# Norms ahead of the queries on ScalarE, K masked after the scores' first pass, and a LayerNorm's gain and bias folded into copies and a bias

## The chip, the cores and the metric

The kernel runs on one core of a Trainium2 chip. A core has five engines that work through programs of their own and meet only at semaphores: TensorE (PE in the profile: matmuls and transposes), VectorE (DVE), ScalarE (ACT), GpSimd (POOL) and SyncE (SP, which here only issues DMAs). Each works strictly in order, so an instruction that waits holds up all behind it. Working memory is SBUF, 128 partitions wide; TensorE writes into PSUM, which has few banks, so that a bank must be read before it is written again. The metric is the time of one execution in microseconds (us), as a median over several runs.

## What is computed

Tokens are 64 x 64 rows of 128 values: 4096 tokens, 32 tiles of 128. There are three parts:

```python
x = x + xattn(layernorm(x), ctx)        # 64 sequences of 64, 16 heads of 8, scores with a decay by distance
src = layernorm(x)                      # x1 below
y = _ln(src + selfattn(src), ln1_g, ln1_b)     # over the 64 sequences, across the other axis
logits = y @ gate_w.T + gate_b          # top 2 of 8 experts
h_e = relu(y @ w1[e].T + b1[e]) @ w2[e].T + b2[e]
out = x + _ln(y + sum(combine_e * h_e), ln2_g, ln2_b)
```

`_ln` normalises (subtracts the mean, divides by the deviation), multiplies by a gain and adds a shift. The gain and shift that the change is about are `ln1_g` and `ln1_b`, 128 values each, one for each feature.

## The kernel before

It runs in stages. **Phase 0** (cross attention) and **phase 1** (self attention) each go over 32 tiles in one software pipeline: `run_attention(phase, step)` calls `step(k, phase)` on every engine, and in step k each engine does its part for tiles at different depths: projections for tile k+2, scores for tile k, softmax and transposes for k-1, values for k-2, output projection for k-3, the norm after it for k-4 and k-5, in phase 1 also the gate (k-6, k-7) and the routing (k-10 to k-13). A step is therefore the unit of time, and the order of the lines in `step` is the order of the work on an engine.

The names that matter, with their lines before the change:

- ScalarE: `probt` (L376) copies the transposed probabilities out of PSUM, `ot_sb` (L390), `tok_t` (L396) and `xt` (L402) are small transposed copies, L408 is the exponential, `q_sb` (L418, two halves) and `vb` (L425, two) are queries and values, L436 normalises the input (`xn`), L442 the attention's result (`res`; semaphore `y_ready`).
- VectorE: `kx` (L723) adds K's bias and masks K into four copies; L746 (phase 0, scores plus decay) or L748 (phase 1, maximum) is the first pass over the scores `ps_s`; L772 or L775 is the second; L754 makes the shift of the norm from GpSimd's `rs_b`.
- GpSimd: L500 and L502 make 1/deviation for two tiles at a time, in odd steps only; L551 subtracts the maximum in phase 0; L526 and L528 split the experts' weights in two parts; L518 and L520 multiply by `ln1_g` and add `ln1_b` in phase 1; L543 scatters a token's row to its expert's region of `packed`, twice for each tile.
- SyncE: in its step k it waits for `y_ready` of tile k-5 (phase 0), stores that tile, and only behind that issues the loads of expert weights (L285) and of a slice of the experts' bias `b1_wide` (L286).

At the end of phase 0 the result is handed to phase 1 by DMA (L246); TensorE runs meaningless matmuls (`keep_warm`, L922) where it would be idle. After phase 1 the scatters go on until all tokens lie in `packed`. Then the **expert stage** takes 72 tiles of packed rows: transpose (L1086), `x_hi` and `x_lo` (L463, L845: the value in two parts), three matmuls with `w1` (L1095 to L1097), bias (L853), relu, matmuls with `w2`, and a scatter of the result by GpSimd (L563), whose places are computed in L876. Results and places lie in rings of four: L876 for tile 4 waits until the scatter of tile 0 has landed. The **combine stage** adds the two results of a token to its row in `x_all` and applies the second norm.

## Time and profile before

| | us |
|---|---|
| median of 3 runs | 701.08 (700.53 to 703.06) |
| the profiled execution, its time | 697.44 |
| its span, first to last instruction | 695.5 |
| phase 0, first scores to scores of tile 31 | 24.7 to 181.7 |
| change of phases, to the first scores of phase 1 | 181.7 to 212.7 |
| phase 1, to about the scores of tile 31 | 212.7 to 394 |
| rest of the routing and scatters, to the first expert transpose | 394 to 451.6 |
| expert stage | 451.6 to 640 |
| combine stage | 640 to 695.5 |
| busy: PE, DVE, ACT, POOL | 524.0, 493.9, 360.3, 360.6 |

The engines' shares over the whole span say little here, because every stage has another limit: a stage is read by its own busy times, and by which wait ends last in one of its steps.

### The profile page before, as it was taken

To read this page: it belongs to the slowest core of one execution; us is meant where nothing else is said; L and a number is where in the kernel's file an instruction comes from. 1 tells how busy PE (TensorE), PEld (TensorE's weight loads), DVE (VectorE), ACT (ScalarE), POOL (GpSimd) and SP (SyncE) were. 2 spreads that over 40 slices of the span, in tenths; PEclk is the share of its full clock that TensorE was granted. 3 is DMA by queue.
4 is the path that set the end of the run, shared out by engine and by line. 5 is a ranking of instruction groups with operands and counts; after the bars stand their busy time and mean duration, and the time that the engine had idled before them with its cause. 6 is when DMAs were issued, how large, how long until landed. Compare 5 with 4: busy or idle time off the path is not lost.

```text
span 695.5 us, 18968 instructions
## 1 busy us (share of the span) xinstructions
PE 524.0 (75%) x6144; PEld 440.2 (63%) x6145; DVE 493.9 (71%) x1424; ACT 360.3 (52%) x818; POOL 360.6 (52%) x494
## 2 busy tenths in 40 slices
PE   6799888888779899898888851099899889895000
PEld 6677677676667677777667641087788778784000
DVE  1488888787715778778677736377787788775885
ACT  1488888888615788857566530033333333331221
POOL 2268888887720032656555777623433333333564
PEclk9999999999989999989798855589999999998555
DMA  4712223232210000001100116211111111112542
GB/s 146 167 37 64 76 77 85 72 86 73 79 37 2 1 19 14 28 29 36 32 30 30 36 46 167 78 42 51 56 53 49 53 54 53 49 57 70 150 106 60
DMA packets 60663, 42.65 MB, mean 61 GB/s; under 512 B 7472, under 2 KB 56624, under 8 KB 60592
## 3 DMA queue, kind: packets, MB, share of 16 engines
q1 hardware_dynamic: 54204, 31.23, 17.0%
q0 software_dynamic: 4352, 8.95, 3.9%
q10 hardware_dynamic: 2036, 1.52, 0.7%
q8 instruction: 44, 0.72, 0.4%
q14 instruction: 27, 0.22, 0.1%
HBM read 23.28 MB, written 14.20 MB: 54 GB/s over the span
## 4 chain that ended last, share of the span: by engine, by line
PE 52%; DVE 14%; POOL 13%; issue 8%; ACT 8%; DMA 3%; ACTq 1%; DVEq 0%; SPq 0%; POOLq 0%
PE ps_s L940 7%; PE ps_o L1017 6%; POOL packed L543 5%; PE ps_pt L1105 4%; PE ps_pt L1034 4%; ACT probt L376 4%; DVE prob L775 3%; PE ps_s L1095 3%; PE ps_y L1121 3%; PE ps_in L1030 3%; PE ps_o L1121 3%; PE ps_s L1096 2%; PE ps_s L1097 2%; DVE x_all L902 2%; PE ps_o L922 2%
## 5 line engine op out<-in xcount | busy, mean ns | idle before, releaser
L563 POOL DMA_INDIRECT results<-probt,xs_place x72 | 68.9, 957 | 121.1 <-DVE probt L880 117.3
L723 DVE SCALAR_TENSOR_TENSOR kx<-ps_qk,columns,shapes 128x512 f32<-128x512 f32 x64 | 48.0, 751 | 76.6 <-PE ps_qk L989 66.8
L940 PE MATMUL ps_s<-kx,q_sb 64*64 64x256 f32 x1024 | 72.7, 400 | 20.0 <-DVE prob L775 19.7
L1017 PE MATMUL ps_o<-vb,probt 128*64 128x18 f32 x2048 | 75.2, 217 | 16.3 <-ACT probt L376 15.7
L1034 PE MATMUL ps_pt<-shapes,prob 128*128 128x128 f32 x512 | 81.7, 286 | 3.3 <-ACT prob L408 3.1
L1017 PEld LDWEIGHTS ps_o<-vb,probt 128*64 128x64 f32 x2048 | 68.9, 144 | 23.6 <-ACT probt L376 20.8
L551 POOL TENSOR_TENSOR prob<-prob,neg_max 128x1024 f32<-128x1024 f32 x32 | 60.8, 1901 | 34.9 <-DVE neg_max L772 34.7
L469 ACT ACTIVATE h_hi<-ps_pt 128x512 fp32r<-128x512 f32 x72 | 43.0, 597 | 67.6 <-PE ps_pt L1105 67.6
L543 POOL DMA_INDIRECT packed<-x_all,slot_u x64 | 66.0, 1032 | 21.4 <-issue 14.1
L418 ACT ACTIVATE q_sb<-ps_in,bias_q,shapes 128x128 f32<-128x128 f32 x128 | 51.6, 453 | 40.7 <-PE ps_in L1030 40.7
L376 ACT ACTIVATE probt<-ps_pt 128x1024 f32<-128x1024 f32 x64 | 65.5, 1023 | 10.4 <-PE ps_pt L1034 9.1
L408 ACT ACTIVATE prob<-prob 128x1024 f32<-128x1024 f32 x64 | 68.2, 1065 | 3.3 <-POOL prob L551 3.1
L1034 PEld LDWEIGHTS ps_pt<-shapes,prob 128*128 128x128 f32 x512 | 62.0, 147 | 6.5 <-ACT prob L408 4.3
L940 PEld LDWEIGHTS ps_s<-kx,q_sb 64*64 64x64 f32 x1024 | 35.7, 136 | 39.2 <-issue 24.7
L463 ACT ACTIVATE x_hi<-ps_in 128x128 fp32r<-128x128 f32 x72 | 20.0, 277 | 72.9 <-PE ps_in L1086 72.9
L858 DVE SCALAR_TENSOR_TENSOR h_lo<-ps_pt,h_hi 128x512 fp32r<-128x512 f32 x72 | 49.5, 688 | 6.1 <-ACT h_hi L469 4.4
L1086 PE MATMUL ps_in<-shapes,xs 128*128 128x128 f32 x72 | 21.1, 293 | 40.5 <-DMA xs<-packed 23.8
L853 DVE TENSOR_TENSOR probt<-ps_s,b_wide 128x512 f32<-128x512 f32 x72 | 49.2, 683 | 1.8 <-PE ps_s L1097 1.6
L845 DVE TENSOR_TENSOR x_lo<-ps_in,x_hi 128x128 fp32r<-128x128 f32 x72 | 20.3, 282 | 39.7 <-issue 27.9
L518 POOL TENSOR_TENSOR res<-res,rows 128x128 f32<-128x128 f32 x32 | 14.6, 456 | 61.2 <-ACT res L442 61.0
L1105 PE MATMUL ps_pt<-shapes,probt 128*128 128x128 f32 x288 | 43.5, 274 | 0.0
L1105 PEld LDWEIGHTS ps_pt<-shapes,probt 128*128 128x128 f32 x288 | 36.1, 141 | 10.0 <-issue 0.2
(153 smaller groups left out, 1404.3 us busy)
## 6 DMA issues: line engine op xcount, KB each, us to landing
xs<-packed SPq DMA_DIRECT2D x72, 64.5 KB, 1.8
w_given<-in_expert_w SPq DMA_DIRECT2D x32, 128.0 KB, 2.2
ctx_in<-in_ctx SPq DMA_DIRECT2D x32, 64.0 KB, 2.9
b_wide<-in_b SPq DMA_DIRECT2D x32, 64.0 KB, 3.2
scratch<-res SPq DMA_DIRECT2D x32, 64.0 KB, 2.3
x_all<-x_all SPq DMA_DIRECT2D x32, 64.0 KB, 1.8
src_all<-scratch SPq DMA_DIRECT2D x8, 256.0 KB, 7.3
prob<-results SPq DMA_DIRECT2D x8, 256.0 KB, 3.8
```

Source lines behind the costliest of these rows:

```text
L376: nc.scalar.activation(probt[:, p % 2, :, :].rearrange("p h q -> p (h q)"), ps_pt[:, :], ACT.Copy).then_inc(att["pt_ready"], 1)
L408: nc.scalar.activation(a, a, ACT.Exp, scale=1.0 / ROOT).then_inc(att["probs_ready"], 1)
L418: line = nc.scalar.activation(q_sb[:, p % 4, half, :], ps_in[:, P:2 * P], ACT.Identity, bias=bias_q[:, phase, half:half + 1], scale=mask_q ...
L543: nc.gpsimd.indirect_dma_start(out=packed, out_offset=bass.IndirectOffsetOnAxis(ap=slot_u[:, c, q:q + 1], axis=0), in_=x_all[:, q, c, :], ...
L551: nc.gpsimd.tensor_tensor(a, a, neg_max[:, p % 2, :].unsqueeze(2).broadcast_to([P, H, S]), ALU.add).then_inc(att["shifted"], 1)
L563: nc.gpsimd.indirect_dma_start(out=results, out_offset=bass.IndirectOffsetOnAxis(ap=xs_place[:, kp % 4, :], axis=0), in_=y_sb[:, kp % 4, : ...
L853: v.tensor_tensor(h_sb[:, kp % 2, :], ps_s[:, F * (kp % 2):F * (kp % 2 + 1)], b1_wide[:, e, :], ALU.add).then_inc(moe["hb_ready"], 1)
L858: v.scalar_tensor_tensor(out=h_lo[:, kp % 2, :], in0=ps_pt[:, F * (kp % 2):F * (kp % 2 + 1)], scalar=0.0, in1=h_hi[:, kp % 2, :].bitcast(F ...
L940: m = nc.tensor.matmul(ps_s[q, 256 * c:256 * c + 256], q_sb[rows_of, p % 4, half, q], kx[rows_of, p % 3, :, q], start=True, stop=True)
L1017: m = nc.tensor.matmul(ps_o[64 * b:64 * b + 64, h * VW:(h + 1) * VW], probt[:, p % 2, h, 64 * b:64 * b + 64], vb[:, p % V_RING, b, h, :, : ...
L1034: m = nc.tensor.transpose(ps_pt[:, h * P:(h + 1) * P], prob[:, p % 2, 2 * h:2 * h + 2, :], ident[:, :])
L1105: m = nc.tensor.transpose(ps_pt[:, F * (kp % 2) + c * P:F * (kp % 2) + (c + 1) * P], h_sb[:, kp % 2, c * P:(c + 1) * P], ident[:, :])
```

## The change

1. ScalarE, `step`: the two norms (`xn`, and the norm of the attention's result) stand after the exponential and ahead of `q_sb` and `vb`, where they stood behind them. The second is done one step later (tile k-6, not k-5).
2. VectorE, `step`: `kx` stands behind the scores' first pass. The norm's shift (L754) is made for tile k-5, one step later. GpSimd still makes its factor for k-4.
3. Phase 1 writes the normalised row without `ln1_g` and `ln1_b` straight to `x_all`, from ScalarE; L518 and L520 of GpSimd are gone. Gate, routing and scatter move one step back (k-7, k-8, k-14), and there is one more step.
4. The gain and shift go into the copies instead: `tok_t` and `x_hi` are copied with a scale (and a bias) from `ln1_col`, `x_lo` takes the scale, and `ln1_b @ w1[e]` is added to the experts' bias: 24 matmuls and 8 additions in steps 32 to 35, at the end of phase 0, in place of 18 of the 30 turns of `keep_warm` there.
5. `x_all`, which the combine stage needs with gain and shift, gets them from GpSimd in 8 operations of 128 x 1024, between its last scatter of phase 1 and its first scatter of the expert stage.

```diff
+                    nc.scalar.activation(tok_t[:, p % 2, :], ps_y[:, P:2 * P], ACT.Identity, bias=ln1_col[:, 1:2], scale=ln1_col[:, 0:1]).then_inc(att["tok_ready"], 1)
...
+                p = k + 4
+                if phase == 0 and live(p, phase):
+                    rs = rs_a[:, p // 2 % 2, p % 2, :]
+                    act.wait_ge(att["x_shift"], p // 2 + 1)
+                    if p >= 2:
+                        act.wait_ge(att["in_done"], p - 1)
+                    nc.scalar.activation(xn[:, p % 2, :], x_all[:, p, 0, 0:D], ACT.Identity, bias=rs[:, 2:3], scale=rs[:, 1:2]).then_inc(att["xn_ready"], 1)
+
+                p = k - 6
+                if live(p, phase):
+                    rs = rs_b[:, p // 2 % 2, p % 2, :]
+                    act.wait_ge(att["y_shift"], p // 2 + 1)
+                    z = x_all[:, p - NT, 0, 0:D] if phase else res[:, p % 4, 1, :]
+                    nc.scalar.activation(z, res[:, p % 4, 0, :], ACT.Identity, bias=rs[:, 2:3], scale=rs[:, 1:2]).then_inc(att["y_ready"], 1)
...
+                    nc.scalar.activation(x_hi[:, kp % 2, :], ps_in[:, 0:P], ACT.Identity, bias=ln1_col[:, 2:3], scale=ln1_col[:, 0:1]).then_inc(moe["xhi_ready"], 1)
...
-                p = k - 5
-                if phase == 1 and live(p, phase):
-                    q, z, zn = p - NT, res[:, p % 4, 0, :], res[:, p % 4, 1, :]
-                    pool.wait_ge(att["y_norm"], q + 1)
-                    nc.gpsimd.tensor_tensor(z, zn, ln1[:, 0, :], ALU.mult).then_inc(att["y_gain"], 1)
-                    pool.wait_ge(att["y_gain"], q + 1)
-                    nc.gpsimd.tensor_tensor(x_all[:, q, 0, 0:D], z, ln1[:, 1, :], ALU.add).then_inc(att["y_ready"], 1)
-
...
+            for n in range(4):
+                pool.wait_ge(packed_out[n], 2 * 16 * NT // 4)
+            for n in range(4):
+                x = x_all[:, 8 * n:8 * n + 8, 0, 0:D]
+                nc.gpsimd.tensor_tensor(x, x, ln1[:, 0:1, :].broadcast_to([P, 8, D]), ALU.mult).then_inc(moe["x_gain"], 1)
+                pool.wait_ge(moe["x_gain"], n + 1)
+                nc.gpsimd.tensor_tensor(x, x, ln1[:, 1:2, :].broadcast_to([P, 8, D]), ALU.add).then_inc(moe["x_beta"], 1)
...
+                k -= 1
...
-                p = k + 2
-                if live(p, phase):
-                    dve.wait_ge(att["k_done"], p + 1)
-                    if p >= 3:
-                        dve.wait_ge(att["scores_done"], p - 2)
-                    nc.vector.scalar_tensor_tensor(
-                        out=kx[:, p % 3, :, :], in0=ps_qk[:, 0:P].unsqueeze(1).broadcast_to([P, G4, P]),
-                        scalar=bias_qk[:, phase, 1:2], in1=mask_k[:, :].unsqueeze(2).broadcast_to([P, G4, P]),
-                        op0=ALU.add, op1=ALU.mult).then_inc(att["kx_ready"], 1)
...
                         nc.vector.tensor_reduce(high, sc, AX.X, ALU.max, negate=True).then_inc(att["max_ready"], 1)
 
-                p3 = k - 4
+                p2 = k + 2
+                if live(p2, phase):
+                    dve.wait_ge(att["k_done"], p2 + 1)
+                    if p2 >= 3:
+                        dve.wait_ge(att["scores_done"], p2 - 2)
+                    nc.vector.scalar_tensor_tensor(
+                        out=kx[:, p2 % 3, :, :], in0=ps_qk[:, 0:P].unsqueeze(1).broadcast_to([P, G4, P]),
+                        scalar=bias_qk[:, phase, 1:2], in1=mask_k[:, :].unsqueeze(2).broadcast_to([P, G4, P]),
+                        op0=ALU.add, op1=ALU.mult).then_inc(att["kx_ready"], 1)
...
+                p3 = k - 5
                 if p3 % 2 and live(p3, phase):
                     rs = rs_b[:, p3 // 2 % 2, :, :]
                     dve.wait_ge(att["y_rstd"], p3 // 2 + 1)
...
+                if phase == 0 and NT <= k < NT + N_EXP // 2:
+                    if k == NT:
+                        dve.wait_ge(const2_in, 16 * (NT + 1))
+                    for e in (2 * (k - NT), 2 * (k - NT) + 1):
+                        dve.wait_ge(moe["b1_done"], e + 1)
+                        v.tensor_tensor(b1_wide[:, e, :], ps_s[:, F * (e % 2):F * (e % 2 + 1)], b1_wide[:, e, :], ALU.add).then_inc(moe["b1_ready"], 1)
...
-                    v.tensor_tensor(x_lo[:, kp % 2, :], ps_in[:, 0:P], x_hi[:, kp % 2, :].bitcast(FP32), ALU.subtract).then_inc(moe["xlo_ready"], 1)
+                    v.scalar_tensor_tensor(out=x_lo[:, kp % 2, :], in0=ps_in[:, 0:P], scalar=ln1_col[:, 0:1], in1=x_hi[:, kp % 2, :].bitcast(FP32),
+                                           op0=ALU.mult, op1=ALU.subtract).then_inc(moe["xlo_ready"], 1)
...
-                if phase == 0 and NT <= k < NT + 4:
+                if phase == 0 and NT <= k < NT + N_EXP // 2:
+                    if k == NT:
+                        pe.wait_ge(att["scores_read"], NT)
+                        pe.wait_ge(moe["w_lo_ready"], NT // 2)
+                        pe.wait_ge(moe["ln1_b_ready"], 2)
+                    for e in (2 * (k - NT), 2 * (k - NT) + 1):
+                        if e >= 2:
+                            pe.wait_ge(moe["b1_ready"], e - 1)
+                        a = ps_s[:, F * (e % 2):F * (e % 2 + 1)]
+                        nc.tensor.matmul(a, ln1_b_wide[:, 1, :], w1_split[:, e, :, 0, :], start=True, stop=False)
+                        nc.tensor.matmul(a, ln1_b_wide[:, 0, :], w1_split[:, e, :, 1, :], start=False, stop=False)
+                        nc.tensor.matmul(a, ln1_b_wide[:, 0, :], w1_split[:, e, :, 0, :], start=False, stop=True).then_inc(moe["b1_done"], 1)
+                if phase == 0 and k == NT + 3:
                     pe.wait_ge(att["v_ready"], 2 * NT)
-                    keep_warm(ps_in, 12 if k == NT + 3 else 6)
+                    keep_warm(ps_in, 12)
```

First place: ScalarE in the middle of phase 0, one step before the change and one after it. The rows from one `probt` to the next are one step.

```order
L376 ACTIVATE probt<-ps_pt 128x1024
L390 ACTIVATE ot_sb<-ps_y 128x128
L402 ACTIVATE xt<-ps_y 128x128
L408 ACTIVATE prob<-prob 128x1024
L418 ACTIVATE q_sb<-ps_in,bias_q,shapes 128x128 x2
L425 ACTIVATE vb<-ps_in 64x16x8 x2
L436 ACTIVATE xn<-x_all,rs_a 128x128
L442 ACTIVATE res<-res,rs_b 128x128
```

```order
L377 ACTIVATE probt<-ps_pt 128x1024
L391 ACTIVATE ot_sb<-ps_y 128x128
L403 ACTIVATE xt<-ps_y 128x128
L409 ACTIVATE prob<-prob 128x1024
L417 ACTIVATE xn<-x_all,rs_a 128x128
L424 ACTIVATE res<-res,rs_b 128x128
L438 ACTIVATE q_sb<-ps_in,bias_q,shapes 128x128 x2
L445 ACTIVATE vb<-ps_in 64x16x8 x2
```

`xn` and `res` moved from behind `vb` to between the exponential (`prob`) and `q_sb`.

Second place: VectorE in two steps in the middle of phase 0; `prob<-ps_s` is the first pass over the scores, `neg_max` the second.

```order
L723 SCALAR_TENSOR_TENSOR kx<-ps_qk,columns,shapes 128x512
L746 TENSOR_TENSOR prob<-ps_s,decay 128x1024
L754 SCALAR_TENSOR_TENSOR rs_b<-mv_b,rs_b 128x2
L761 RECIPROCAL inv_sum<-ps_o 128x16
L772 TENSOR_REDUCE neg_max<-prob 128x16
L781 TENSOR_TENSOR o_sb<-ps_o,inv_sum 128x128
```

```order
L734 TENSOR_TENSOR prob<-ps_s,decay 128x1024
L743 SCALAR_TENSOR_TENSOR kx<-ps_qk,columns,shapes 128x512
L766 RECIPROCAL inv_sum<-ps_o 128x16
L777 TENSOR_REDUCE neg_max<-prob 128x16
L786 TENSOR_TENSOR o_sb<-ps_o,inv_sum 128x128
```

`kx` moved behind the first pass. The shift `rs_b` is not in this step now but in the other of each two.

Third place: VectorE at the end of phase 0, the last steps in which a result is read (`res`), with the additions to the experts' bias.

```order
L715 BN_AGGR mv_b<-stats_b 128x2
L754 SCALAR_TENSOR_TENSOR rs_b<-mv_b,rs_b 128x2
L761 RECIPROCAL inv_sum<-ps_o 128x16
L781 TENSOR_TENSOR o_sb<-ps_o,inv_sum 128x128
L691 TENSOR_TENSOR res<-ps_qk,x_all 128x128
L704 BN_STATS stats_b<-res 128x6
L715 BN_AGGR mv_b<-stats_b 128x2
L691 TENSOR_TENSOR res<-ps_qk,x_all 128x128
L704 BN_STATS stats_b<-res 128x6
L715 BN_AGGR mv_b<-stats_b 128x2
L754 SCALAR_TENSOR_TENSOR rs_b<-mv_b,rs_b 128x2
L786 COPY running<-shapes 128x8
```

```order
L696 TENSOR_TENSOR res<-ps_qk,x_all 128x128
L709 BN_STATS stats_b<-res 128x6
L720 BN_AGGR mv_b<-stats_b 128x2
L766 RECIPROCAL inv_sum<-ps_o 128x16
L786 TENSOR_TENSOR o_sb<-ps_o,inv_sum 128x128
L795 TENSOR_TENSOR b_wide<-ps_s,b_wide 128x512 x2
L696 TENSOR_TENSOR res<-ps_qk,x_all 128x128
L709 BN_STATS stats_b<-res 128x6
L720 BN_AGGR mv_b<-stats_b 128x2
L759 SCALAR_TENSOR_TENSOR rs_b<-mv_b,rs_b 128x2
L795 TENSOR_TENSOR b_wide<-ps_s,b_wide 128x512 x2
L696 TENSOR_TENSOR res<-ps_qk,x_all 128x128
```

Two additions of the bias stand ahead of the first row shown now; then two behind `o_sb` of tile 31, two more ahead of the last `res`, and, behind what is shown, two ahead of the last `rs_b`.

## Rows read from the trace of the kernel before

**Rows 1.** Stretches: us, busy PE, PEld, DVE, ACT, POOL, PEclk, DMA share, GB/s.

```profile
24.70:181.70 157.00, 138.68 (x2164) 109.34 (x2163) 128.34 (x309) 131.74 (x295) 122.31 (x168) 1.00 0.31 82
181.70:212.70 31.00, 23.92 (x264) 21.67 (x263) 9.59 (x29) 10.87 (x22) 13.19 (x22) 0.89 0.18 45
212.70:289.00 76.30, 70.84 (x1057) 57.38 (x1057) 59.73 (x139) 58.89 (x137) 18.76 (x39) 1.00 0.04 12
289.00:394.00 105.00, 90.37 (x1222) 74.93 (x1226) 76.08 (x234) 67.82 (x156) 62.34 (x99) 0.86 0.11 32
296.00:304.00 8.00, 7.98 (x87) 7.01 (x91) 5.62 (x19) 3.35 (x10) 3.08 (x6) 0.58 0.09 28
394.00:451.60 57.60, 17.15 (x187) 13.99 (x187) 28.30 (x118) 10.15 (x23) 41.39 (x51) 0.56 0.32 91
```

**Rows 2.** Timeline of a phase 0 step, ScalarE: start, duration (us), instruction, [idle before].

```profile
104.56 0.81 ACT L418 ACTIVATE q_sb<-ps_in,bias_q,shapes 128x128 f32<-128x128 f32 x2 [0.62 <-PE ps_in L1030]
...
105.87 0.49 ACT L436 ACTIVATE xn<-x_all,rs_a 128x128 f32<-128x128 f32 x1
...
106.77 1.02 ACT L376 ACTIVATE probt<-ps_pt 128x1024 f32<-128x1024 f32 x1
...
108.00 1.07 ACT L408 ACTIVATE prob<-prob 128x1024 f32<-128x1024 f32 x1
```

**Rows 3.** Timeline of the same step, TensorE.

```profile
107.84 1.11 PE L1017 MATMUL ps_o<-vb,probt 128*64 128x18 f32 x32 [0.61 <-ACT probt L376]
```

**Rows 4.** Timeline of the same stretch, GpSimd.

```profile
100.31 1.90 POOL L551 TENSOR_TENSOR prob<-prob,neg_max 128x1024 f32<-128x1024 f32 x1 [1.38 <-DVE neg_max L772]
...
105.72 1.90 POOL L551 TENSOR_TENSOR prob<-prob,neg_max 128x1024 f32<-128x1024 f32 x1
```

**Rows 5.** Timeline of a phase 1 step, VectorE, ScalarE and TensorE.

```profile
249.24 0.75 DVE L723 SCALAR_TENSOR_TENSOR kx<-ps_qk,columns,shapes 128x512 f32<-128x512 f32 x1 [0.93 <-PE ps_qk L989]
...
249.90 1.21 DVE L748 TENSOR_REDUCE neg_max<-ps_s 128x16 f32<-128x1024 f32 x1
249.98 1.07 ACT L408 ACTIVATE prob<-prob 128x1024 f32<-128x1024 f32 x1
...
251.10 0.66 PE L1034 MATMUL ps_pt<-shapes,prob 128*128 128x128 f32 x4
```

**Rows 6.** Waits from 289 to 394 us: waiting instruction <- releaser, us, times, longest.

```profile
DVE rs_b L754 <- POOL rs_b L502: 10.8, 7, 1.9
...
PE ps_s L940 <- DVE prob L775: 15.0, 10, 2.3
```

**Rows 7.** Timeline of the change of phases, VectorE and the DMA queue of SyncE.

```profile
187.33 0.45 SPq L286 DMA_DIRECT2D b_wide<-in_b  x1
...
188.41 0.29 DVE L781 TENSOR_TENSOR o_sb<-ps_o,inv_sum 128x128 f32<-128x128 f32 x1
```

**Rows 8.** The page's DMA issues: KB each, median us to landing.

```profile
b_wide<-in_b SPq DMA_DIRECT2D x32, 64.0 KB, 3.2
```

**Rows 9.** Groups of instructions, whole span: busy us, mean ns, idle before.

```profile
L551 POOL TENSOR_TENSOR prob<-prob,neg_max 128x1024 f32<-128x1024 f32 x32 | 60.8, 1901 | 34.9 <-DVE neg_max L772 34.7
...
L853 DVE TENSOR_TENSOR probt<-ps_s,b_wide 128x512 f32<-128x512 f32 x72 | 49.2, 683 | 1.8 <-PE ps_s L1097 1.6
...
L396 ACT ACTIVATE tok_t<-ps_y 128x128 f32<-128x128 f32 x32 | 8.7, 273 | 8.2 <-PE ps_y L994 8.2
...
L463 ACT ACTIVATE x_hi<-ps_in 128x128 fp32r<-128x128 f32 x72 | 20.0, 277 | 72.9 <-PE ps_in L1086 72.9
...
L581 POOL TENSOR_TENSOR x_all<-x_all,rows 128x512 f32<-128x512 f32 x7 | 8.2, 1173 | 0.0
```

**Rows 10.** The chain that ended last, at the last packed scatter.

```profile
446.60 2.28 DMA packed<-x_all,slot_u
```

**Rows 11.** Timeline of the first expert steps, GpSimd and VectorE.

```profile
461.32 0.96 POOL L563 DMA_INDIRECT results<-probt,xs_place  x1 [13.77 <-DVE probt L880]
...
464.58 0.15 DVE L876 TENSOR_TENSOR xs_place<-xs,shapes 128x1 uint32<-128x1 f32 x1
```

84 lines of the change are left out of this document (37 added, 47 removed).

## The prediction

> **What bounds the kernel now.** I read the busy times by stretch first, since each stage has its own limit, then one step of each stage on the timeline, then the waits. In phase 0, 31 steps take 157.0 us, 5.06 each, at full clock, with TensorE, ScalarE, VectorE and GpSimd busy 139, 132, 128 and 122 us of it: no engine is full, but four are close [rows 1]. The step is a loop between ScalarE and TensorE. ScalarE waits 0.62 for TensorE before the queries at 104.56, then does queries and values, `xn` at 105.87, the norm of the result, and only at 106.77 `probt`, for which TensorE idles 0.61 [rows 2, 3]. Phase 1 has two halves. The first 15 steps take 76.3 us, 5.09 each, at clock 1.00; the next 16 take 105.0, 6.56 each, at 0.86, though the attention in them is the same [rows 1]. What is new there is seen in the waits: VectorE waits 10.8 us for the norm's factor that GpSimd makes behind its scatters, and TensorE, behind VectorE's second pass, 15.0 us [rows 6]. After such a wait the granted clock falls to the lower level (1.2 GHz, 0.58 on average in one step), and that step takes 8.0 us with TensorE busy in 7.98 of them [rows 1]. After phase 1 the GpSimd scatters set the end (busy 41.4 of 57.6 us), and the expert stage starts when the last has landed, 2.28 us after 446.60 [rows 1, 10].
>
> **The change part by part.** The sum is made against the profiled execution, 697.4 us, which is 3.6 us under the median of the runs shown, 701.1; the same 3.6 go on top at the end. All terms are in us.
>
> *Phase 0, ScalarE's norms ahead of the queries.* From `xn` to `probt` is 106.77 - 105.87 = 0.90 for both norms [rows 2]. Moved, they fill the 0.62 in which ScalarE waits for the queries' matmul. What is left of its loop is 5.06 - 0.62 = 4.44. TensorE's is 5.06 - 0.61 = 4.45. VectorE's first pass no longer stands behind `kx`, whose wait for K is like the 0.93 seen in phase 1 [rows 5]. GpSimd is the uneven one: its subtraction at 105.72 comes 5.41 after the one at 100.31, since in odd steps it also makes the factors for two tiles, and in the other step it idles 1.38 [rows 4]. Over two steps it needs 2 x 5.06 - 1.38 = 8.7, so 4.4 a step; but at a pitch of 4.45 every second subtraction would be almost 1 us late, and the exponential with it, and now norms, queries and `probt` all stand behind the exponential. Also `xn` needs a shift that VectorE makes behind the first pass and `kx`. Ends: 4.45 (-19) and 5.06 (0). I take 4.8 a step, a little nearer to the upper end because both late partners stand right ahead of the moved work: 31 x -0.26 = -8.
>
> *Change of phases.* Two things. The norm, and with it `y_ready`, comes a step later but ahead of queries and values: 106.77 - 104.56 - 0.90 = 1.31 for those, so 5.06 - 1.31 = 3.75 late [rows 2]. SyncE waits for it in its own queue, ahead of the loads of expert weights and bias. The last bias load, issued at 187.33, is then issued at 191.1 and lands, after 3.2, at 194.3 [rows 7, 8]. VectorE, in step 32, is done with `o_sb` at 188.41 + 0.29 = 188.7, and the new wait for the whole bias stands there: up to 5.6 us, with the `res` of tile 29, and through it TensorE's values of tile 31, queued behind it. Second, the additions: 8 of 128x512, 0.68 each as L853, 5.5 together [rows 9]. Together that is 11. The stretch has holes (VectorE busy 9.6 of 31 us [rows 1]), and the last results are 2 to 3 steps behind. If the load were in time, six additions would still stand ahead of the last result: 4. So from +4 to +11; I take +8, nearer the upper end, since the late load isn't hidden by anything that I can name. The new matmuls take the place of fillers, for nothing.
>
> *Phase 1, first half.* `kx` takes 0.66 up to the next start and waited 0.93 [rows 5]. Once it is behind the first pass, the second pass can start earlier by up to 0.4, where VectorE sets the step: -6 at most. Against it: `tok_t`, a plain copy of 0.27, becomes an ACTIVATE with scale and bias from memory, like `xn` at 0.49 [rows 9, 2]. It stands ahead of the exponential, which ends at 249.98 + 1.07 = 251.05; TensorE's transposes start at 251.10, so there is no room [rows 5]. That is +0.2 in each of the 9 steps that have `tok_t`: +2 at most. I take -2.
>
> *Phase 1, second half.* GpSimd's factor is now used one step later than it is made, so a scatter ahead of it no longer holds VectorE; and a multiplication and an addition a step leave GpSimd. What remains is a first-half step and VectorE's routing operations: I take 5.3 against 6.56, 16 x -1.26 = -20. Ends: 5.09, -23; and if only the 10.8 of waits go and the clock falls as often as now, -11.
>
> *Until the experts.* These two leave GpSimd here too, but the scatters begin one step later, so one pair of scatters more is left behind the last scores: 2 scatters of about 1 us [rows 11] against what goes. From +2.6 to -6; -1.5.
>
> *Gain and shift on GpSimd.* Eight operations of 128x1024 from 446.60 + 2.28 = 448.9 on. The nearest rows: L551, the same size, 1.90; L581, the same kind at half the size, 1.17, doubled 2.35 [rows 9]. So they end 15.2 to 18.8 later, at 464.1 to 467.7, and the first scatter of results, now at 461.32 after an idle of 13.77, goes then and lands 2.3 later (as [rows 10]), at 466.4 to 470.0. L876 of tile 4, which needs this landing, ran at 464.58 [rows 11]. VectorE waits there 1.8 to 5.4, everything of the expert stage is behind it, and TensorE's clock may fall as it did after waits of this length; a step at the lower level cost up to 3 more [rows 1]. +2 to +9; I take +4.5.
> The Trainium skill ("GPSIMD Engine Reference", section 3.1) speaks against this place: it gives a two-input elementwise operation on this engine about twice VectorE's time, and 4497 ns for 2048 fp32 elements. By it one of the eight would take about 2.25 (an estimate from that page), 18.0 for the eight; by L551's row it is 15.2. The first would make this term about +6, the second about +3.
>
> *Expert stage and start.* `x_hi` grows as `tok_t` does, but ScalarE waits 72.9 us in this stage for what it copies [rows 9]; `x_lo` keeps its size. Three small operations are new at the start. Together +0.5, from 0 to +5, if `x_lo` with its scale should be slower by 0.06 a tile, 72 times.
>
> Sum: -8 + 8 - 2 - 20 - 1.5 + 4.5 + 0.5 = -18.5. 697.4 - 18.5 = 678.9, and with 3.6 for the median 682.5.
>
> **The rivals.** (A) Phase 0 reaches its engines' 4.5 and the bias load is hidden: -17 for -8, and +4 for +8, thus 669.5. For it: four engines have their room; against it: the uneven GpSimd steps. (B) The clock goes on falling in the second half of phase 1: -11 for -20, thus 691.5. For it: TensorE idles a few tenths in each step; against it: the first half idles as well (busy 70.8 of 76.3) and stays at 1.00 [rows 1]. (C) Phase 0 gains nothing, because ScalarE, waiting for a shift that now stands behind `kx`, holds the queries just as it held `probt`: 690.5. (D) The slower side: the eight GpSimd operations cost far more than their rows. The wait is 448.9 + 8d + 2.3 - 464.6 = 8d - 13.4; the rest of the change gains 23, so from d = 5.0 us for one operation the kernel is slower by over 3.5. At d = 5.5 the wait is 30.6, and the time 708.7. Against it: 128x1024 at 1.90 beside a busy VectorE.
>
> **How the numbers follow.** Forecast 0.50, with its own range 675 to 690; A 0.15; B 0.15; C 0.10; D 0.04; others 0.06, spread on both sides. 670 to 695 leaves out D, half of A and most of the rest. A change of 0.5% (3.5 us) is about what can be told from none. Faster by more: the forecast, A, B, C nearly whole: 0.87. Within it: 0.07, combined mishaps of C with the upper ends. Slower: D and a little more, 0.06.
>
> **What would show it.** Starts of the scores 4.7 to 4.9 apart in phase 0; about 5.1 in the first half of phase 1 and 5.2 to 5.4 in the second, with the wait for the factor gone and the clock at 1.00; 37 to 42 from the scores of tile 31 to the first of phase 1, with VectorE waiting for a DMA ahead of its first bias addition; the eight GpSimd operations at 1.9 to 2.4 and a wait of L876 of 2 to 5. It is wrong if the second half stays above 6, or if the change of phases takes over 43.

## The result, and the profile after

The changed kernel takes 667.33 us (median of 4 runs, 665.07 to 669.38), the kernel before beside it 700.81 (699.02 to 703.06): a ratio of 0.952, with 0.949 to 0.956 as its 95% interval. The forecast was 682.5 with a range of 670 to 695, so the direction was right and the size was not: 15.2 us more were gained than forecast, 2.7 beyond the range's end. The profiled execution took 666.53, its span 664.6.

The stretches of the changed kernel, cut at the same events as [rows 1] (first scores, scores of tile 31, first scores of phase 1, and so on), with the same columns, and behind them the expert and the combine stage:

```profile
24.70:169.90 145.20, 139.56 (x2165) 109.48 (x2163) 129.13 (x309) 129.23 (x293) 122.30 (x168) 1.00 0.34 90
169.90:209.10 39.20, 26.85 (x256) 22.60 (x255) 15.44 (x36) 11.08 (x23) 13.08 (x22) 0.91 0.16 43
209.10:280.50 71.40, 69.62 (x1054) 55.81 (x1053) 59.77 (x134) 57.62 (x135) 8.86 (x20) 1.00 0.03 10
280.50:361.00 80.50, 78.36 (x1219) 63.20 (x1218) 73.92 (x232) 67.19 (x155) 46.81 (x64) 1.00 0.14 42
361.00:414.30 53.30, 15.12 (x191) 12.54 (x191) 29.32 (x126) 12.08 (x25) 40.28 (x43) 0.61 0.36 102
414.30:608.00 193.70, 168.47 (x1152) 148.67 (x1152) 150.68 (x432) 75.93 (x144) 83.81 (x79) 0.98 0.17 49
608.00:664.60 56.60, 0.00 (x0) 0.00 (x0) 40.24 (x138) 13.19 (x32) 28.36 (x30) 0.50 0.44 111
```

Against [rows 1], in us: phase 0 157.0 to 145.2, change of phases 31.0 to 39.2, phase 1's halves 76.3 to 71.4 and 105.0 to 80.5, until the experts 57.6 to 53.3, and from the first expert transpose to the end 243.9 to 250.3. TensorE is busy in 97% of both halves of phase 1 now, at clock 1.00.

ScalarE in phase 0, timeline, one long step (answers to [rows 2]):

```profile
103.11 0.48 ACT L417 ACTIVATE xn<-x_all,rs_a 128x128 f32<-128x128 f32 x1
103.50 0.48 ACT L424 ACTIVATE res<-res,rs_b 128x128 f32<-128x128 f32 x1
103.88 0.79 ACT L438 ACTIVATE q_sb<-ps_in,bias_q,shapes 128x128 f32<-128x128 f32 x2
104.57 0.58 ACT L445 ACTIVATE vb<-ps_in 64x128 f32<-64x128 f32 x2
105.17 1.02 ACT L377 ACTIVATE probt<-ps_pt 128x1024 f32<-128x1024 f32 x1
```

The wait of 0.62 ahead of the queries is gone, and `probt` follows the values at once. Over the whole of phase 0, ScalarE's waits ahead of the queries fell from 20.8 us to 0.7, and TensorE's for `probt` from 14.9 to 1.1.

The change of phases: SyncE's queue, VectorE and TensorE (answers to [rows 7]):

```profile
179.44 0.45 SPq L287 DMA_DIRECT2D b_wide<-in_b  x1
```

```profile
182.40 1.29 DVE L795 TENSOR_TENSOR b_wide<-ps_s,b_wide 128x512 f32<-128x512 f32 x2 [5.57 <-DMA b_wide<-in_b]
```

```profile
183.94 1.22 PE L1031 MATMUL ps_o<-vb,probt 128*64 128x18 f32 x32 [4.12 <-DVE res L696]
```

The last bias load is issued at 179.44 and VectorE waits 5.57 for its landing; TensorE, behind it, 4.12. This is the place and nearly the size that the prediction gave (up to 5.6).

GpSimd and VectorE around the gain and shift of `x_all` (answers to [rows 10, 11]):

```profile
411.65 2.16 POOL L554 TENSOR_TENSOR x_all<-x_all,rows 128x1024 f32<-128x1024 f32 x1 [1.50 <-DMA packed<-x_all,slot_u]
...
418.29 2.18 POOL L556 TENSOR_TENSOR x_all<-x_all,rows 128x1024 f32<-128x1024 f32 x1
420.42 2.21 POOL L554 TENSOR_TENSOR x_all<-x_all,rows 128x1024 f32<-128x1024 f32 x1
...
427.14 2.21 POOL L556 TENSOR_TENSOR x_all<-x_all,rows 128x1024 f32<-128x1024 f32 x1
429.50 1.00 POOL L564 DMA_INDIRECT results<-probt,xs_place  x1
```

```profile
418.32 2.16 DVE L889 TENSOR_TENSOR xs_place<-xs,shapes 128x1 uint32<-128x1 f32 x1
...
421.87 0.78 DVE L889 TENSOR_TENSOR xs_place<-xs,shapes 128x1 uint32<-128x1 f32 x1
```

```profile
431.91 0.16 DVE L889 TENSOR_TENSOR xs_place<-xs,shapes 128x1 uint32<-128x1 f32 x1 [2.98 <-DMA results<-probt,xs_place]
```

Eight operations of 2.16 to 2.21 end at 429.35; the place instruction of tile 4 waits 2.98 (forecast 1.8 to 5.4). For tiles 0 to 3 the same instruction took 2.16, 0.78, 0.71 and 0.37, where it takes 0.15 for the other 68: the forecast has nothing of that.

### The profile page after: what moved, and what is told of

Same layout as the page of the kernel before. It is cut to its first block, busy times and chain, and to the rows that moved or that the text cites. A ratio compares the mean times of both kernels' runs of the same rounds, so it can differ in the third digit from the quotient of the medians.

```text
span 664.6 us, 18905 instructions
## 1 busy us (share of the span) xinstructions
PE 514.2 (77%) x6132; PEld 427.6 (64%) x6133; DVE 504.8 (76%) x1434; ACT 371.4 (56%) x818; POOL 348.9 (53%) x438
## 4 chain that ended last, share of the span: by engine, by line
PE 41%; DVE 8%; ACT 7%; issue 6%; POOL 4%; DMA 3%; ACTq 0%; DVEq 0%; SPq 0%; POOLq 0%
PE ps_s L954 5%; PE ps_pt L1048 5%; PE ps_pt L1131 4%; ACT prob L409 4%; PE ps_s L1121 3%; PE ps_y L1147 3%; PE ps_o L1147 3%; PE ps_s L1122 2%; PE ps_s L1123 2%; DVE x_all L916 2%; PE ps_y L1146 2%; PE ps_o L1146 2%; POOL packed L536 2%; PE ps_in L1112 2%; ACT tok_t L397 2%
## 5 line engine op out<-in xcount | busy, mean ns | idle before, releaser
L1048 PE MATMUL ps_pt<-shapes,prob 128*128 128x128 f32 x512 | 78.3, 277 | 8.2 <-ACT prob L409 5.9
L464 ACT ACTIVATE x_hi<-ps_in,columns 128x128 fp32r<-128x128 f32 x72 | 32.9, 457 | 80.1 <-PE ps_in L1112 80.1
L1031 PE MATMUL ps_o<-vb,probt 128*64 128x18 f32 x2048 | 71.4, 212 | 7.4 <-DVE res L696 4.1
L1031 PEld LDWEIGHTS ps_o<-vb,probt 128*64 128x64 f32 x2048 | 65.0, 138 | 13.9 <-DVE res L696 5.4
L954 PE MATMUL ps_s<-kx,q_sb 64*64 64x256 f32 x1024 | 70.0, 389 | 0.7 <-DVE prob L780 0.6
L377 ACT ACTIVATE probt<-ps_pt 128x1024 f32<-128x1024 f32 x64 | 65.5, 1024 | 8.2 <-PE ps_pt L1048 6.8
L1048 PEld LDWEIGHTS ps_pt<-shapes,prob 128*128 128x128 f32 x512 | 58.0, 141 | 14.7 <-ACT prob L409 14.4
L857 DVE SCALAR_TENSOR_TENSOR x_lo<-ps_in,columns,x_hi 128x128 fp32r<-128x128 f32 x72 | 24.7, 343 | 44.3 <-ACT x_hi L464 42.4
L736 DVE TENSOR_REDUCE neg_max<-ps_s 128x16 f32<-128x1024 f32 x32 | 39.2, 1224 | 16.2 <-PE ps_s L954 16.1
L734 DVE TENSOR_TENSOR prob<-ps_s,decay 128x1024 f32<-128x1024 f32 x32 | 39.2, 1224 | 15.0 <-PE ps_s L954 14.5
L954 PEld LDWEIGHTS ps_s<-kx,q_sb 64*64 64x64 f32 x1024 | 33.1, 132 | 19.2 <-ACT q_sb L438 7.1
```

What stands on the lines that cost most here:

```text
L377: nc.scalar.activation(probt[:, p % 2, :, :].rearrange("p h q -> p (h q)"), ps_pt[:, :], ACT.Copy).then_inc(att["pt_ready"], 1)
L954: m = nc.tensor.matmul(ps_s[q, 256 * c:256 * c + 256], q_sb[rows_of, p % 4, half, q], kx[rows_of, p % 3, :, q], start=True, stop=True)
L1031: m = nc.tensor.matmul(ps_o[64 * b:64 * b + 64, h * VW:(h + 1) * VW], probt[:, p % 2, h, 64 * b:64 * b + 64], vb[:, p % V_RING, b, h, :, : ...
L1048: m = nc.tensor.transpose(ps_pt[:, h * P:(h + 1) * P], prob[:, p % 2, 2 * h:2 * h + 2, :], ident[:, :])
```

## The experiments

Every version was timed beside the kernel before on the same chip, two or four versions at a time, in five sessions; the medians of the kernel before were 699.5 to 702.3 in them. The table sums up the profiles by stage, in us, cut as above; "start" is up to the first scores, "end" from the first expert transpose on. Between versions that do not differ there, start and phase 0 together vary by some 2 us, the change of phases goes from 39.2 to 42.5 (e5) and the stretch until the experts from 52.6 to 55.1, while the halves of phase 1 agree within 0.1. So differences of 2 to 3 us in those columns, or in a total, are not read. The rows above are cut at rounded times and differ from the table by up to 0.2.

In the fences of code, calls on semaphores are partly left off; where an edit only moves blocks, the fence names the blocks in their order, in place of the code.

| | start | phase 0 | change | 1st half | 2nd half | until experts | end | median |
|---|---|---|---|---|---|---|---|---|
| before | 24.7 | 157.0 | 31.0 | 76.3 | 104.8 | 57.8 | 243.9 | 700.8 |
| changed | 24.7 | 145.1 | 39.2 | 71.5 | 80.5 | 53.3 | 250.3 | 667.3 |
| e1 norms behind | 29.1 | 164.5 | 40.2 | 71.5 | 80.5 | 53.5 | 249.9 | 692.8 |
| e2 mask ahead | 23.8 | 150.9 | 39.7 | 76.2 | 83.2 | 53.0 | 250.3 | 679.7 |
| e3 shift early | 24.4 | 144.2 | 37.8 | 71.5 | 91.4 | 56.5 | 250.5 | 680.0 |
| e4 loads ahead | 23.7 | 144.1 | 34.4 | 71.4 | 80.4 | 52.8 | 250.3 | 659.5 |
| e5 no gain | 23.5 | 144.6 | 42.5 | 71.5 | 80.5 | 55.0 | 245.2 | 662.0 |
| e6 gain spread | 24.2 | 144.4 | 40.0 | 71.5 | 80.5 | 54.9 | 245.0 | 664.3 |
| e7 no bias work | 25.1 | 144.2 | 30.9 | 71.4 | 80.5 | 55.1 | 247.8 | 656.2 |
| e8 plain copy | 24.2 | 144.5 | 40.1 | 70.0 | 77.7 | 52.6 | 248.6 | 659.6 |
| e9 order alone | 24.0 | 144.2 | 30.8 | 70.1 | 77.8 | 60.3 | 244.2 | 654.0 |
| e10 bias late | 24.5 | 144.8 | 30.7 | 71.5 | 80.5 | 52.9 | 250.5 | 657.4 |
| e11 gate folded | 23.9 | 144.2 | 39.2 | 70.0 | 77.7 | 52.6 | 250.9 | 660.5 |
| e12 all four | 24.4 | 144.2 | 30.7 | 70.0 | 77.8 | 52.5 | 244.0 | 646.4 |
| e13 e9, shift early | 25.1 | 144.3 | 30.8 | 70.0 | 94.6 | 62.1 | 243.7 | 673.9 |
| e14 norms ahead only | 24.6 | 150.1 | 32.1 | 76.3 | 86.0 | 59.8 | 244.1 | 674.8 |
| e15 mask behind only | 28.1 | 156.4 | 30.8 | 73.1 | 104.8 | 58.0 | 244.6 | 700.5 |
| e16 both, no later step | 22.6 | 143.8 | 32.8 | 70.5 | 86.3 | 59.1 | 245.1 | 660.9 |
| e17 place, one input | 23.7 | 144.8 | 39.5 | 71.5 | 80.5 | 55.0 | 251.4 | 668.3 |
| e18 e12 and e17 | 24.2 | 144.1 | 30.6 | 70.0 | 77.7 | 54.1 | 244.2 | 645.7 |

### One part undone (e1 to e4)

**e1**, the norms' two blocks on ScalarE moved back:

```diff
@@ ScalarE, step
-  exponential; xn (k+4); norm (k-6); queries; values
+  exponential; queries; values; xn (k+4); norm (k-6)
```

> The changed kernel with ScalarE's two norms put back behind the queries and values (still tile k-6 for the second). Theory N (the gain of phase 0, 157.0 to 145.2 us, is the norms' move: they filled the wait ahead of the queries and left the way to probt): phase 0 goes back to 155 to 158, 5.0 to 5.1 a step, and the kernel to about 678. Rival K (most of it came from K's mask standing behind the first pass): phase 0 stays within 145 to 149 and the kernel within 2 of 667. Phase 1 has the second norm alone; by the chain seen after the change (exponential, then TensorE's transposes) it should not move by more than 2 in either case.

Measured: 692.75 us, 25 more than the changed kernel; phase 0 is 164.5, so more came back than had been gained, and the start is 4.4 longer; phase 1 is the same to 0.1. Theory N names the place, but its size (155 to 158, the kernel at 678) was off. The waits of phase 0 of this version (waiting instruction <- releaser, us, times, longest) show what else there is:

```profile
ACT q_sb L419 <- PE ps_in L1044: 31.2, 31, 3.8
...
PE ps_qk L1003 <- DMA ctx_in<-in_ctx: 9.7, 13, 1.9
```

ScalarE's wait ahead of the queries is back, and TensorE waits 9.7 us for loads of `ctx`. SyncE issues them behind its wait for the norm; in this version the norm is both a step later and last in its step. Why the start is longer is not followed up; in e15, which has the mask behind and the norms behind too, it is 28.1.

Phase 1's second half stays at 80.5 here, though the norms are behind. That comes back with e14.

**e2**, K's mask back ahead of the first pass:

```diff
@@ VectorE, step
-  first pass (k); kx (k+2)
+  kx (k+2); first pass (k)
```

> The changed kernel with K's mask put back ahead of the scores' first pass on VectorE. Theory K: the part of the gain in phase 1's first half (76.3 to 71.4) and about 1 to 2 more of the second half's come from this, with 4.4 to 4.5 a step before the gate starts; undone, phase 1's two parts grow by 4 to 6 together, the kernel to about 672, and phase 0 by at most 2. Rival: the first half's gain came from the norm's move ahead of the queries; then phase 1 stays within 1 us. A third possibility, that in phase 0 the first pass waits with the mask: phase 0 up by 4 or more.

Measured: 679.68. The mask's place is worth 4.7 in phase 1's first half and 2.7 in the second, together 7.4 where theory K has 4 to 6, and 5.8 in phase 0, as the third possibility has it. The shift of the input's norm (`rs_a`) stays behind the first pass in this version.

**e3**, the norm's shift made in the step in which GpSimd makes its factor:

```diff
-                p3 = k - 5
+                p3 = k - 4
                 if p3 % 2 and live(p3, phase):
```

> The changed kernel with the norm's shift made by VectorE for tile k-4, as before, in the step in which GpSimd makes its factor. Theory L (the second half's gain, 105.0 to 80.5, comes from the shift being a step later, so that GpSimd's scatters no longer hold VectorE): the wait for the factor returns, with drops of the clock; the second half goes to 90 to 103, the kernel to 677 to 690. Rival G (taking the multiplication and addition from GpSimd was enough): the second half stays at 80 to 84, and the kernel within 3 of 667.

Measured: 679.95. Theory L: the second half is 91.5 at clock 0.96, and the wait for the factor is back:

```profile
277.90:369.40 91.50, 81.66 (x1223) 65.60 (x1222) 74.96 (x232) 67.30 (x155) 46.77 (x64) 0.96 0.12 37
```

```profile
DVE rs_b L759 <- POOL rs_b L503: 7.6, 4, 2.2
```

**e4**, SyncE's loads ahead of its wait:

```diff
@@ SyncE, step
-  wait y_ready (k-5), hand over; loads of expert_w and b1
+  loads of expert_w and b1; wait y_ready (k-5), hand over
```

> The changed kernel with SyncE's loads of the experts' weights and bias issued ahead of the wait for the norm of tile k-5, instead of behind it. Theory W (VectorE's wait of 5.57 us for the bias at the change of phases is on the path): the change of phases goes from 39.2 to 33.5 to 35.5, the kernel to 661.5 to 664. Rival (the last results of phase 0 and the additions set it anyway): 38 to 40, and the kernel within 1 of 667. The hand-over's DMAs come at most a fraction of a us later.

Measured: 659.49; the change of phases is 34.4, so the wait for the load cost 4.8 of the 8.2, and no wait of VectorE for the bias is left. Theory W, with a kernel 2 us better than it said.

### The costs of the folding (e5 to e8)

**e5**, GpSimd's eight operations of 128x1024 left out:

```diff
-            for n in range(4):
-                x = x_all[:, 8 * n:8 * n + 8, 0, 0:D]
...
-            dve.wait_ge(moe["x_beta"], 4)
```

> The changed kernel without GpSimd's eight operations (gain and shift of x_all are left out, so the combine stage adds rows without them). Theory P (they are the loss behind the routing: from the first expert transpose on, 243.9 us before, 250.3 after): 5 to 6.5 us less, the kernel at about 661, with no wait of the place instruction of tile 4 and no drop of the clock behind it. Rival X (x_hi and x_lo, longer by 0.07 to 0.18 us a tile, cost a good part of the 6.4): only 2 to 4 less, kernel at 663.5 to 665.5.

**e6**, the same work in pieces behind the scatters of the expert loop:

```diff
+                if looping and k % 2 == 0:
+                    x = x_all[:, bass.ds(turn[0] * 2 - 4, 2), 0, 0:D]
+                    if k % 4:
...
+                        nc.gpsimd.tensor_tensor(x, x, ln1[:, 1:2, :].broadcast_to([P, 2, D]), ALU.add)
+                    else:
+                        nc.gpsimd.tensor_tensor(x, x, ln1[:, 0:1, :].broadcast_to([P, 2, D]), ALU.mult)
```

> The changed kernel with the gain and shift of x_all on GpSimd spread over the expert loop: one pair of tiles ahead of it, and in each of the 15 turns of the loop one multiplication and one addition of 128x256, behind a scatter. Theory S (GpSimd has room there, busy 84 of 194 us): as good as leaving the operations out, the kernel at 660.5 to 662.5. Rival L (each of the 30 operations, some 0.6 us, locks VectorE out of its place instruction with its two inputs in SBUF and delays a scatter): the loop grows by 0.1 to 0.2 a turn or more, the kernel at 663 to 668.

Measured: 661.96 (660.43 to 664.56) and 664.29 (662.43 to 664.73). From the first expert transpose on, e5 and then e6, with the columns of [rows 1]:

```profile
417.50:662.70 245.20, 167.09 (x1152) 148.04 (x1152) 188.00 (x570) 89.11 (x176) 97.28 (x102) 0.87 0.24 64
```

```profile
415.50:660.50 245.00, 165.58 (x1152) 146.45 (x1152) 189.05 (x570) 89.13 (x176) 119.24 (x132) 0.87 0.24 64
```

The place of the eight operations costs 5.1 (250.3 to 245.2); spread, they cost nothing that this stretch shows, though GpSimd is busy 22 us more in it. Theory P holds: in e5 the place instruction waits for nothing and takes 0.15. In e6 this stretch is as theory S has it, but the kernel's median, 2 above what S said, lies in the range of rival L; the runs of the two versions overlap, so the medians do not decide. The place instruction takes at most 0.31 in e6 (0.178 on average, for 0.151 in e5), so the lock that L names is there, and small.

**e7**, matmuls and additions of the bias left out, fillers in their place:

```diff
-                        v.tensor_tensor(b1_wide[:, e, :], ps_s[:, F * (e % 2):F * (e % 2 + 1)], b1_wide[:, e, :], ALU.add)
...
-                        nc.tensor.matmul(a, ln1_b_wide[:, 1, :], w1_split[:, e, :, 0, :], start=True, stop=False)
...
+                    keep_warm(ps_in, 12 if k == NT + 3 else 6)
```

> The changed kernel without the 24 matmuls of the shift with w1 and VectorE's 8 additions (the shift's part of the experts' bias is left out), with the fillers of before in their place, and so without the wait for the bias load at the end of phase 0. Theory W+A: the wait of 5.57 and the additions are the whole of the 8.2 that the change of phases grew by; it goes to 31 to 32.5, the kernel to about 660. Rival Y (a third or more of it is the norm, handed over a step later): it stays at 34 or more, the kernel at 662 or more. Earlier loads alone gave 34.4.

Measured: 656.15. The change of phases is 30.9, so all 8.3 were the bias, as theory W+A has it: 4.8 the load's lateness (e4), the other 3.5 the additions and their matmuls, which no run separates. The expert part is 2.5 shorter and the stretch ahead of it 1.8 longer, for which there is no explanation here; the kernel is 4 better than was said.

**e8**, `tok_t` without scale and bias:

```diff
-                    nc.scalar.activation(tok_t[:, p % 2, :], ps_y[:, P:2 * P], ACT.Identity, bias=ln1_col[:, 1:2], scale=ln1_col[:, 0:1])
+                    nc.scalar.activation(tok_t[:, p % 2, :], ps_y[:, P:2 * P], ACT.Copy)
```

> The changed kernel with tok_t as a plain copy (gain and shift are left out of the gate's input, so the routing, and with it the experts' tiles, may differ a little). Theory T (the copy with scale and bias delays the exponential by 0.1 to 0.2 a step, with no room behind it): 2.5 to 5 us less over the 25 steps with it, phase 1's second half 77 to 79 instead of 80.5. Rival (TensorE is full there, 78.4 of 80.5 busy, and the copy has room): within 0.5 us.

Measured: 659.55; the halves of phase 1 take 70.0 and 77.7, together 4.3 less over 24 steps, 0.18 a step. Theory T; the median fell by 7.8, and the part beyond 4.3 lies in stages that scatter by as much. In the changed kernel the copy is seen ahead of the exponential, and TensorE waiting behind it:

```profile
242.34 0.45 ACT L397 ACTIVATE tok_t<-ps_y,columns 128x128 f32<-128x128 f32 x1
242.68 0.28 ACT L403 ACTIVATE xt<-ps_y 128x128 f32<-128x128 f32 x1
242.84 1.06 ACT L409 ACTIVATE prob<-prob 128x1024 f32<-128x1024 f32 x1
```

```profile
243.96 0.66 PE L1048 MATMUL ps_pt<-shapes,prob 128*128 128x128 f32 x4 [0.23 <-ACT prob L409]
```

### The order without the folding, and the folding made cheap (e9 to e12)

**e9**, parts 1 and 2 of the change with their later steps, but gain and shift by GpSimd in phase 1 as before:

```diff
+                p = k - 6
+                if phase == 1 and live(p, phase):
+                    q, z, zn = p - NT, res[:, p % 4, 0, :], res[:, p % 4, 1, :]
+                    pool.wait_ge(att["y_norm"], q + 1)
+                    nc.gpsimd.tensor_tensor(z, zn, ln1[:, 0, :], ALU.mult).then_inc(att["y_gain"], 1)
...
+                    nc.gpsimd.tensor_tensor(x_all[:, q, 0, 0:D], z, ln1[:, 1, :], ALU.add).then_inc(att["y_ready"], 1)
@@ tok_t, x_hi, x_lo, the bias and x_all as before the change
```

> The first two parts of the change alone: norms ahead of the queries and a step later, K's mask behind the first pass, the shift a step later, gate, routing and scatters one step back. Gain and shift are multiplied and added by GpSimd in phase 1 as before the change, and nothing is folded. Theory O (the order alone made the gain, and the folding paid little or nothing: 8.3 for the bias, 5 for the eight operations and 4.3 for the copy are its cost): phase 0 at 144 to 145, phase 1's second half at 80 to 86, the kernel at 650 to 662, faster than the changed kernel's 667. Rival F (the folding is needed, since the two operations on GpSimd stand ahead of the factor and the scatters, and the second half's gain beyond the 10.9 of the later shift and 2.7 of the mask is theirs): the second half at 88 or more, until the experts 3 or more longer, the kernel at 662 to 675.

Measured: 654.04, 13.3 less than the changed kernel. Theory O, with the second half 2 below the 80 to 86 that it gave. The second half and the stretch until the experts, columns as in [rows 1]:

```profile
269.20:347.00 77.80, 77.35 (x1223) 63.21 (x1222) 74.34 (x230) 64.25 (x155) 61.11 (x97) 1.00 0.14 43
347.00:407.30 60.30, 16.38 (x192) 14.06 (x191) 30.75 (x128) 10.62 (x25) 44.71 (x57) 0.59 0.33 90
```

The second half takes 77.8 with GpSimd's 32 small operations in it (97 instructions, busy 61.1), so with the norms ahead of the queries and the shift a step later, taking them away gives nothing there. They do cost something where GpSimd sets the end (60.3 against 53.3 until the experts), and with the early shift (e13, below). By stage, the folding as the change makes it costs 8.4 at the change of phases, 4.1 in phase 1 and 6.1 in the end, and gives 7.0: 11.6, and with the 1.6 by which start and phase 0 differ the 13.1 between the two spans.

**e10**, the bias work moved behind phase 1, and **e11**, gain and shift folded into the gate's weights and bias once at the start:

```diff
@@ TensorE, behind run_attention(1, step)
+            for e in range(N_EXP):
...
+                nc.tensor.matmul(a, ln1_b_wide[:, 0, :], w1_split[:, e, :, 0, :], start=False, stop=True)
...
@@ VectorE, ahead of the expert stage
...
+                v.tensor_tensor(b1_wide[:, e, :], ps_s[:, F * (e % 2):F * (e % 2 + 1)], b1_wide[:, e, :], ALU.add)
```

> The changed kernel with the 24 matmuls and 8 additions of the experts' bias behind phase 1, where TensorE is busy 15 and VectorE 29 of 53 us while GpSimd scatters, and the fillers of before at the end of phase 0. Theory: free there; change of phases 31.0, from there as before, the kernel at 658 to 660. Rival (the 5.5 us on VectorE stand between its work and the first expert tiles, or the matmuls at the low clock do): 2 to 5 of the 8.3 come back between phase 1 and the experts, the kernel at 661 to 664.

```diff
@@ VectorE, at the start (TensorE: ps_o = ln1_b_f x gate_t)
+            nc.vector.tensor_tensor(bias_g[:, :], ps_o[:, 2 * D:2 * D + N_EXP], bias_g[:, :], ALU.add)
+            nc.vector.tensor_scalar(gate_t[:, :], gate_t[:, :], ln1_col[:, 0:1], None, ALU.mult)
@@ ScalarE
+                    nc.scalar.activation(tok_t[:, p % 2, :], ps_y[:, P:2 * P], ACT.Copy)
```

> The changed kernel with tok_t as a plain copy and the gain and shift folded into the gate's weights and bias instead, once at the start (a matmul with 8 columns, three small operations on VectorE). Theory (the plain copy alone gave 4.3 in phase 1's 31 steps): phase 1 at 70.0 and 77.7, start 0.5 to 1 longer, the kernel at 662 to 664. Rival (part of what the plain copy gave came from its other routing): at 664 to 666, with the steps of phase 1 as in the changed kernel.

Measured: 657.35 and 660.52. The bias is free in its new place: 30.7 at the change of phases and 52.9 until the experts. The gate's folding gives the 70.0 and 77.7 of e8, and no cost at the start is to be seen. The medians lie 0.7 and 1.5 below what was expected.

**e12**, the edits of e4, e6, e10 and e11 together:

> The changed kernel with four edits together: earlier loads, gain and shift of x_all spread over the expert loop, the experts' bias behind phase 1, the gate's weights folded at the start. If the prices add (the loads and the bias share one, 8.3; 5.4; 4.3): 667.3 - 18 = 649, range 647 to 652. If they overlap, 653 or more.

Measured: 646.36 (645.66 to 647.06), ratio to before 0.923 (0.919 to 0.927): the prices add, 0.6 below the range given for that. This beats both kernels, and e9 by 7.7: made this way the folding pays, nearly all of it in the stretch until the experts (52.5 against 60.3). Its last stretch, from the first expert transpose on:

```profile
399.60:643.60 244.00, 166.13 (x1152) 147.07 (x1152) 190.47 (x570) 89.11 (x176) 119.27 (x132) 0.87 0.24 64
```

### The parts of the order one by one (e13 to e16)

**e13** is e9 with the edit of e3:

> The first two parts of the change alone (no folding), with the shift made for tile k-4 again. Without the folding the second half of phase 1 took 77.8 us; with the folding and the early shift 91.4. Theory J (the later shift is worth more while GpSimd also multiplies and adds, since these stand between its scatters and the next factor): 95 to 104 here, the kernel at 671 to 680. Rival S (the shift's price is 11 with or without these two): 87 to 91, the kernel at 663 to 667.

Measured: 673.87, the second half at 94.6. With GpSimd's two operations the early shift costs 16.8 (77.8 to 94.6), without them 10.9 (80.5 to 91.4). Theory J, 0.4 below its 95 to 104. The two are not compared on equal terms: e3 has the longer `tok_t` besides.

**e14**, **e15** and **e16** start from the kernel before and put in only the norms' new place, only the mask's, and both, with every tile in its old step:

```diff
@@ e14, ScalarE, step
-  exponential; queries; values; xn (k+4); norm (k-5)
+  exponential; xn (k+4); norm (k-5); queries; values
@@ e15, VectorE, step
-  kx (k+2); rs_a shift (k+5); first pass (k)
+  first pass (k); kx (k+2); rs_a shift (k+5)
```

> The kernel before, with nothing changed but ScalarE's two norms standing ahead of the queries (same tiles, no step later). Theory N: phase 0 from 157.0 to about 151, as the changed kernel has it with K's mask ahead; phase 1 the same but for a little, since GpSimd gets the normalised row earlier: second half 98 to 105. Rival H (in a step in which the norm's shift comes late, it now holds the queries): phase 0 at 154 or more, or the second half above 106.

> The kernel before, with nothing changed but K's mask (and the input norm's shift) behind the scores' first pass. With the norms behind, the changed kernel took 164.5 us in phase 0, 7.5 more than before. Theory D (that was the norm of the result a step later, which keeps SyncE from issuing the next load of ctx; TensorE waited 9.7 us for it): here, with the norm in its old step, phase 0 at 155 to 158, phase 1's first half at 71 to 74. Rival M (the mask behind the first pass itself costs it while the norms are behind): phase 0 at 161 or more.

> The kernel before with both reorderings and no tile a step later. Theory: phase 0 at 144 to 147 as in the changed kernel, the first half 70 to 72, and the second half 92 to 103, because the factor is still used in the step in which GpSimd makes it: the kernel at 672 to 680. So the later step would be worth 15 to 25. Rival (the reorderings are enough, since the mask now stands between the factor's making and its use and gives it 0.7 us): second half 78 to 88, kernel at 655 to 665.

Measured: 674.80, 700.49 and 660.85. In e14, phase 0 is as theory N has it (150.1), but the second half is 86.0, 12 below the lower end of what was expected:

```profile
283.10:369.10 86.00, 77.95 (x1218) 64.17 (x1219) 75.15 (x232) 64.79 (x155) 60.55 (x96) 1.00 0.13 39
```

The waits suggest why. In this half of the kernel before, and then of e14:

```profile
POOL res L518 <- ACT res L442: 28.7, 16, 4.4
```

```profile
POOL res L518 <- ACT res L422: 10.5, 12, 1.0
...
DVE rs_b L754 <- POOL rs_b L502: 2.8, 8, 0.7
```

Before, GpSimd waited 28.7 us for ScalarE's norm, which stood last in its step, and only then came its multiplication, its scatters and the next factor. With the norm ahead of the queries it waits 10.5, VectorE waits 2.8 for the factor against 10.8 in [rows 6], and the clock stays at 1.00. That the norms' place gives 18.8 is measured; the way there is read from the waits. The size of GpSimd's wait alone says little: in the first half of the kernel before (212.7 to 289) it waits as long for the same norm, but there VectorE has no wait for the factor, and the clock is 1.00:

```profile
POOL res L518 <- ACT res L442: 29.6, 9, 3.8
```

The same place is worth nothing in the changed kernel: with the norms behind (e1) the second half is 80.5 as well, and VectorE does not wait for the factor. There GpSimd no longer multiplies the normalised row, so it does not wait for ScalarE's norm ahead of the factor, and the factor is used a step later besides. So the norms' move on one side, and the folding with the later shift on the other, are two ways to most of the same gain. Which of the folding and the later shift is enough when the norms stand behind is open: no run has the norms behind with one of them alone.

Phase 0 makes a square: 157.0 before, 150.1 with the norms ahead, 156.4 with the mask behind, 143.8 with both. The mask's place (with `rs_a`'s shift, which moves with it here) is worth 0.6 with the norms behind and 6.3 with them ahead. The start moves too: 28.1 in e15 and 22.6 in e16, for 24.7 before, which is not explained; in e15 it takes up the 3.8 gained in phase 0 and the first half, so that version is not faster. In e15, phase 0 has no wait for a DMA, so theory D stands: the 9.7 us of e1 come from the norm in a later step, behind the values. In e16 the second half takes 86.3, as its rival had it; the later step (of the norm, its shift, the gate and the routing) gives the last 8.5 (e9: 77.8). That the early shift with the later norm (e13, 94.6) is worse than neither being later (86.3) is measured and not explained.

### The place instruction (e17, e18)

```diff
-                    v.tensor_tensor(xs_place[:, kp % 4, :], xs[:, kp % 4, D:D + 1], padding_at[:, bass.ds(p, 1)], ALU.max)
+                    v.tensor_scalar(xs_place[:, kp % 4, :], xs[:, kp % 4, D:D + 1], padding_at[:, bass.ds(p, 1)], None, ALU.max)
```

> The changed kernel with the place instruction's padding as a per-partition scalar instead of a second tensor from SBUF (the same result). In the changed kernel this instruction of one column took 2.16 us beside GpSimd's operations of 128x1024, ending with one of them, where it takes 0.15 otherwise. Theory P (its two SBUF inputs need what GpSimd's operation holds): 0.15 to 0.2 everywhere here, the kernel 0 to 2 less than 667, since VectorE waits for the first landing of results behind it anyway. Rival (the long time is something else, such as a late input or the write): it stays at 1 to 2 us beside GpSimd's operations.

> The version with four edits together (646.4) with the place instruction's padding as a scalar as well. If GpSimd's operations of 128x256 in the loop hold VectorE at it: 0.5 to 2 less, 644.5 to 646; if not, within 0.5 us of 646.4.

Measured: 668.31 and 645.69 (645.31 to 646.92). In e17 the instruction for tile 1 starts in the middle of an operation of GpSimd, as it did in the changed kernel, and takes 0.20 in place of 0.78. VectorE's and GpSimd's rows:

```profile
421.85 0.20 DVE L889 TENSOR_SCALAR xs_place<-xs,shapes 128x1 uint32<-128x1 f32 x1
```

```profile
421.18 2.21 POOL L554 TENSOR_TENSOR x_all<-x_all,rows 128x1024 f32<-128x1024 f32 x1
```

So the form with one tensor as input is not held, which is theory P. It takes 0.20 everywhere, though, where the other form takes 0.15 when nothing holds it: over the 72 tiles 14.6 us in e18 for 11.4 in e12. It buys nothing: VectorE then waits 4.2 in place of 2.98 for the first landing of results, and neither version is faster by more than its runs scatter.

## Why the prediction was right or wrong

The profiled executions give 30.9 for a forecast 18.5. The other 2.8 of the 15.2 are in the step from profile to median, where I carried over 3.6 and the changed kernel has 0.8. The direction and the places of gain and loss were right; the terms that failed are those of phase 0, of both halves of phase 1 and of the stretch until the experts, each taken too small (by 3.8, 2.9, 4.5 and 2.8).

**Phase 0: -8 forecast, -11.8 measured.** The term's size failed, in the choice "I take 4.8 a step". The pitch is 4.68, and 4.65 in most versions. I chose near the upper end because GpSimd's late factors and the shift behind the mask stood ahead of the moved work; over the whole phase ScalarE waited 7.0 for the one and 2.5 for the other, 0.3 a step together. What I wrote of the mask's move ("no longer stands behind `kx`") was half of the term: e2 gives 5.8 for it and e14 6.9 for the norms alone, and e15 shows that it needs the other.

**Change of phases: +8 forecast, +8.2 measured.** Right, by its parts: VectorE waits 5.57 (up to 5.6 forecast), e4 gives 4.8 for it, e7 the rest.

**Phase 1, first half: -2 forecast, -4.9 measured.** The gain from `kx` was given as up to 6 and is 4.7 (e2). The copy's +0.2 a step is 0.18 (e8). I cut the first too much, and both were named. (With the gate a step later, 8 steps of this half have `tok_t`, not 9.)

**Phase 1, second half: -20 forecast, -24.5 measured.** The failed step is "What remains is a first-half step and VectorE's routing operations: I take 5.3". A first-half step was taken as 5.09, the mean of the kernel before, though my own term for the first half had just made it shorter. With the mask back ahead (e2) the second half takes 83.2, 5.2 a step, nearly my figure; the mask's place gives 2.7 of the missing 4.5. The steps take 5.0 now, and 5.3 in every fourth but the last, with TensorE busy 78.4 of 80.5.

The two causes that I named, the later shift and the relief of GpSimd, do lead there without the norms' move: e1 has 80.5. But I had not seen that the norms' new place alone, for which I had no term in phase 1, gives 18.8 (e14), nor that with it in place the two operations give nothing (e9). The way to it was in the waits of the kernel before, where GpSimd waits 28.7 us of this half for ScalarE's norm; I followed the wait for the factor back only as far as the scatters. The shift's step is worth 10.9 with the norms ahead (e3), not the whole.

**Until the experts: -1.5 forecast, -4.3 measured.** Within the ends given; the size was taken too small, and versions alike in it scatter by up to 2.5. Here the two operations count: e9 takes 7.0 more than the changed kernel.

**Gain and shift on GpSimd, expert stage: +5 forecast, +6.4 measured.** The eight operations cost 5.1 (e5) for a forecast 4.5. One takes 2.16 to 2.21, nearer to the 2.25 estimated from the page's figure (the Trainium skill, "GPSIMD Engine Reference", section 3.1) than to the 1.90 of [rows 9]; that page was the better guide to this price. From the first to the eighth expert transpose the changed kernel takes 18.4 for 14.5 before, 3.9 more; the rest is spread over the stage. It is not shown to be the price of `x_hi` and `x_lo` (0.46 and 0.34 each, for 0.28 before): e12 has both and takes 244.0 in the whole, as the kernel before.

Of the rivals none came true. A (669.5) came nearest in time, by luck: phase 0 gained 11.8, between the forecast's 8 and A's 17, and its hidden bias load did not happen; the rest of the way comes from terms that A left as forecast. B is excluded by the clock of 1.00, C by the 11.8 that phase 0 gained, D by 2.2 for an operation.

## What to carry to other kernels

When a wait is to be priced, follow the releaser back through its own waits: behind GpSimd's late factor stood ScalarE's order, two engines away. A reordering can be worth 0.6 alone and 6.3 beside another (the mask in phase 0), or 18.8 alone and nothing beside others (the norms in phase 1), so each is priced with the others in place and without them. The folding that takes work from GpSimd paid here, with the order changed too, in the stage in which that engine sets the end; its own costs (a late load, a longer copy on a full chain, a block of operations between stages) stand elsewhere, and here each of them could be moved to where no cost of it is seen.

## What the runs showed of the hardware

A VectorE instruction of one column with two inputs in SBUF took 2.16 us, in place of 0.15, beside an operation of 128x1024 on GpSimd, and ended with it (418.32 + 2.16 = 420.48; the operation 418.29 + 2.18 = 420.47). The next, 0.78 long, started in the middle of an operation and ended with it too (421.87 + 0.78 = 422.65; 420.42 + 2.21 = 422.63). With one input and a scalar operand the instruction took 0.20 in the middle of such an operation (e17) and 0.20 elsewhere. The Trainium skill ("GPSIMD Engine Reference", section 1) has the SBUF interfaces shared with VectorE and names instructions with two SBUF inputs; the runs here agree and add the size: the short instruction ends only when the long one does.

GpSimd's operations of 128x1024 took 2.16 to 2.21 with two inputs from SBUF in place, one of them a broadcast row, and 1.90 in phase 0 [rows 9]; nothing here tells where that difference comes from.
